# The tail of a windowed attention: slots in operand order, the last result in two parts, additions on GpSimd, fewer identity products

**Profiler page.** The page is one execution under the profiler, slowest core; times in us unless marked ns, Lnnn a source line. Parts: engine busy times, 40 slices in busy tenths (PEclk is TensorE's granted clock), DMA queues, the critical chain, the costliest instruction groups (busy, mean ns, idle before and its releaser), DMA issues.

```text
span 362.6 us, 7357 instructions; the slowest of 8 cores (358.2 to 362.6 us)
## 1 busy us (share of the span) xinstructions
PE 321.9 (89%) x2615; PEld 187.2 (52%) x2615; DVE 271.7 (75%) x631; ACT 263.4 (73%) x777; POOL 236.3 (65%) x262
## 2 busy tenths in 40 slices
PE   4899898997999767889999998999899999997875
PEld 4895565665656545779333343534353435343434
DVE  2488867796877653574999878797889888988773
ACT  1058786767686654217846389999999999999992
POOL 6071777646653557205999806778787878787984
PEclk9999999999999999998999999999999999999999
DMA  5333020422203011103000000000000010000000
GB/s 141 121 62 88 4 45 3 85 37 48 48 10 56 3 31 31 31 0 87 2 0 23 0 2 23 3 22 16 22 16 22 15 24 14 22 17 23 14 4 29
DMA packets 9289, 11.26 MB, mean 31 GB/s; under 512 B 1562, under 2 KB 7332, under 8 KB 9252
## 3 DMA queue, kind: packets, MB, share of 16 engines
q1 hardware_dynamic: 8304, 10.24, 12.6%
q10 hardware_dynamic: 948, 0.55, 0.5%
HBM read 3.69 MB, written 1.06 MB: 13 GB/s over the span
## 4 chain that ended last, share of the span: by engine, by line
PE 39%; ACT 34%; DVE 20%; issue 3%; DMA 2%; SPq 1%; DVEq 0%
ACT junk L1315 13%; ACT z_ring L1327 8%; PE ps L766 6%; ACT big L1220 5%; PE ps L485 4%; PE ps L478 4%; PE ps L668 3%; PE ps L480 3%; PE ps L479 3%; DVE z_ring L1137 3%; DVE big L961 3%; DVE mx L960 3%; ACT big L1209 2%; DMA x_pix<-in_x 2%; PE ps L762 2%
## 5 line engine op out<-in xcount | busy, mean ns | idle before, releaser
L1469 POOL TENSOR_TENSOR acc<-z_ring,acc 128x512 f32<-128x512 f32 x69 | 87.9, 1274 | 23.2 <-ACT z_ring L1327 16.8
L1137 DVE SCALAR_TENSOR_TENSOR z_ring<-ps,ssq,rows_bc 128x256 f32<-128x256 f32 x208 | 86.3, 477 | 2.1 <-DVE ssq L1130 0.3
L1315 ACT ACTIVATE junk<-ps 128x256 f16<-128x256 f32 x208 | 80.8, 461 | 1.1 <-PE ps L824 0.9
L1327 ACT ACTIVATE z_ring<-z_ring 128x1024 f32<-128x1024 f32 x51 | 58.5, 1153 | 0.0
L1315 ACT ACTIVATION_READ_ACCUMULATOR junk<-ps 128x1 f32 x208 | 56.7, 285 | 0.0
L1408 POOL TENSOR_TENSOR big<-big,rz 128x512 f32<-128x512 f32 (+1 forms) x25 | 25.7, 1027 | 42.1 <-DVE rz L975 42.1
L821 PE MATMUL ps<-big,ot 128*128 128x512 f16 x104 | 39.5, 380 | 7.3 <-DVE z_ring L1137 7.3
L1459 POOL TENSOR_TENSOR z_ring<-w_taps,feat 128x512 f32<-128x512 f32 x20 | 27.1, 1376 | 19.7 <-ACT feat L1254 19.7
L822 PE MATMUL ps<-big,ot 128*128 128x512 f16 x104 | 39.4, 379 | 0.0
L969 DVE TENSOR_TENSOR big<-ps,big 128x256 f16<-128x256 f32 (+1 forms) x25 | 10.5, 419 | 31.2 <-ACT big L1226 31.2
L1220 ACT ACTIVATE big<-ps 64x512 f32<-64x512 f32 x49 | 28.7, 586 | 2.3 <-PE ps L638 2.0
(11 more groups left out here) (202 smaller groups left out, 808.7 us busy)
## 6 DMA issues: line engine op xcount, KB each, us to landing
z_ring<-z_ring SPq DMA_DIRECT2D x6, 256.0 KB, 4.0
ot_mix<-ot SPq DMA_DIRECT2D x16, 96.0 KB, 2.1
res_even<-z_ring SPq DMA_DIRECT2D x4, 256.0 KB, 4.0
out<-out_sb SPq DMA_DIRECT2D x8, 128.0 KB, 2.1
feat<-in_w_qkv SPq DMA_DIRECT2D x1, 768.0 KB, 8.9
w_taps<-taps_apart SPq DMA_DIRECT2D x12, 64.0 KB, 3.3
res_odd<-z_ring SPq DMA_DIRECT2D x3, 256.0 KB, 4.2
x_pix<-in_x ACTq DMA_DIRECT2D x4, 128.0 KB, 4.5
```

The source lines that it names most:

```text
L1137: last = V.scalar_tensor_tensor(z_ring[:, slot, u, at], ps[:, pair_bank(2 * p + u), at], ssq[:, slot, 2, n:n + 1], rows_bc[:, 0, :], ALU.m ...
L1315: last = A(junk[:, g % 4 * 2 + o, :], ps[:, pair_bank(g), o * C:(o + 1) * C], ACT.Square, accum_out=ssq[:, g // 2 % ZR, 0, n:n + 1])
L1327: A(z, z, ACT.Prelu, alpha=NEG_SLOPE).then_inc(S["l_ready"], 1)
L1469: G.tensor_tensor(acc[:, u, :], *terms, ALU.add).then_inc(S["l_added"], 1)
```

**Starting point.**

| | us |
|---|---|
| three runs, median (range) | 363.41 (362.53 to 364.05) |
| profiled execution, its time | 364.37 |
| profiled execution, span of its slowest core (all cores 358.2 to 362.6) | 362.6 |
| busy: TensorE, VectorE, ScalarE, GpSimd | 321.9, 271.7, 263.4, 236.3 |
| share of the chain that ended last: TensorE, ScalarE, VectorE | 39%, 34%, 20% |
| granted TensorE clock, 150 to 160, 160 to 165, 165 to 170 | 1.00, 0.67, 0.99 |

**Task.**

```python
def _L0_conv_ref(x, w_qkv, w_out, b_out, rel_h, rel_w):   # 8x8 windows, stride 4: 7x7 windows of 64 pixels
    win = x[:, Ai, Aj, :]
    ...
    attn = jax.nn.softmax(dots, axis=-1)                  # 8 heads
    out = jnp.einsum('bnwhlm,bnwmhd->bnwlhd', attn, v).reshape(B, nH, nW, L, C)
    out = jnp.einsum('bnwlc,oc->bnwlo', out, w_out) + b_out
    out = jnp.moveaxis(out.reshape(B, nH, nW, C, k, k), 3, -1)
    return jnp.zeros_like(x).at[:, Ai, Aj, :].add(out)    # overlapping windows are added
...
x = x + _L0_conv_ref(_gn(x), ...)
x = x + _L1_conv_ref(_gn(x), ...)   # nearest rows, depthwise taps of 7, layer norm, leaky relu, mean
```

**Modification.** After step 24's scores the last slots are written out by hand: sums of step 22, both remaining transposes (the last into the score bank), the values, then the output products of steps 21 and 22, the sums of 23 and 24, and their output products. The last block (64 of 512 columns) of the last band's result goes to another PSUM bank, is copied apart and moved by ScalarE's DMA queue; the other seven go as before. GpSimd adds the odd bands to the image, VectorE the even ones. The identity products before the second norm go from 24 to 20, those at the end from 3, 5 and 1 to 3 and 2.

```diff
-CLOCK_AT_END = {2: 3, 3: 5, 4: 1}
+CLOCK_AT_END = {2: 3, 3: 2}
...
+def turned_bank(t):
+    return S_BANK if t == ALL_STEPS - 1 else PT_BANK
...
@@ SyncE @@
-                sp.dma_start((res_even if b % 2 == 0 else res_odd)[b * 16:b * 16 + 32], res_sb[:, b % 2, :]).then_inc(moved[b % 2], 16)
+                at = slice(0, LATE_BLOCK * L) if b == BANDS - 1 else slice(0, BLOCKS * L)
+                sp.dma_start((res_even if b % 2 == 0 else res_odd)[b * 16:b * 16 + 32, :, at], res_sb[:, b % 2, at]).then_inc(moved[b % 2], 16)
...
@@ TensorE @@
             def turn_probs(t):
                 pe.wait_ge(S["p_scaled"], t + 1)
-                if t >= 1:
+                if t == ALL_STEPS - 1:
+                    pe.wait_ge(S["s_sub"], ALL_STEPS)
+                elif t >= 1:
                     pe.wait_ge(S["pt_copied"], t)
...
             def project_out_step(t):
...
+                            for p, q in zip(borders, borders[1:]):
+                                block = j + side + p
+                                late = block >= LATE_BLOCK
...
+                                ins = mm(ps[:, V_BANK if late else projection_bank(use), block * L:(block + q - p) * L], w[:, ci, side, :],
...
+                if t == ALL_STEPS - 2:
                     ins.then_inc(S["pj_ready"], 1)
+                elif t == ALL_STEPS - 1:
+                    ins.then_inc(S["last_blocks"], 1)
...
-            for t in range(LAST_SLOT + 1):
-                if t < ALL_STEPS:
-                    scores(t)
...
-            keep_clock(24)
+            sums(ALL_STEPS - 3)
+            turn_probs(ALL_STEPS - 2)
+            project_values(ALL_STEPS - 1)
+            turn_probs(ALL_STEPS - 1)
+            project_out_step(ALL_STEPS - 4)
+            project_out_step(ALL_STEPS - 3)
+            sums(ALL_STEPS - 2)
+            sums(ALL_STEPS - 1)
+            project_out_step(ALL_STEPS - 2)
+            project_out_step(ALL_STEPS - 1)
+
+            keep_clock(20)
             turn_image(1)
...
@@ VectorE @@
+                if t == ALL_STEPS - 1:
+                    invert(t)
                 if t in RESULT_SLOT:
                     copy_result(RESULT_SLOT[t], USES[RESULT_SLOT[t]])
                 rows_of_step(t)
+            for t in range(ALL_STEPS - 3, ALL_STEPS):
+                out_low(t)
+            copy_result(BANDS - 1, USES[BANDS - 1])
+            dve.wait_ge(S["last_blocks"], 1)
+            at = slice(LATE_BLOCK * L, BLOCKS * L)
+            V.tensor_tensor(res_sb[:, 0, at], ps[:, V_BANK, at], bias_map[:, at], ALU.add).then_inc(S["last_copied"], 1)
...
-            dve.wait_ge(moved[1], BANDS // 2 * 16)
-            for n in range(4):
-                ready = own.mark(to_x2(n, res_odd, x_pix))
-            dve.wait_ge(moved[0], (BANDS + 1) // 2 * 16)
-            dve.wait_ge(S["dve_own"], ready)
-            for n in range(4):
-                to_x2(n, res_even, x2).then_inc(S["x2_ready"], 1)
+            dve.wait_ge(moved[0], (BANDS + 1) // 2 * 16)
+            for n in range(4):
+                dve.wait_ge(S["x_odd"], n + 1)
+                if n == LATE_BLOCK // 2:
+                    dve.wait_ge(S["moved_last"], 16)
                 at = slice(2 * n, 2 * n + 2)
+                x = x2[:, at, :].rearrange("p k (a l) -> p k a l", a=A4)
+                V.tensor_tensor(x, res_even[:].rearrange("p a (k l) -> p k a l", k=BLOCKS)[:, at], x, ALU.add).then_inc(S["x2_ready"], 1)
...
@@ ScalarE @@
+            copy_probs(ALL_STEPS - 2)
+            copy_out(ALL_STEPS - 3)
+            copy_values(ALL_STEPS - 1)
+            copy_probs(ALL_STEPS - 1)
+            copy_out(ALL_STEPS - 2)
+            copy_out(ALL_STEPS - 1)
+            act.wait_ge(S["last_copied"], 1)
+            at = slice(LATE_BLOCK * L, BLOCKS * L)
+            act.dma_start(res_even[(BANDS - 1) * 16:(BANDS - 1) * 16 + 32, :, at], res_sb[:, 0, at]).then_inc(S["moved_last"], 16)
...
@@ GpSimd @@
+            pool.wait_ge(moved[1], BANDS // 2 * 16)
+            for n in range(4):
+                at = slice(2 * n, 2 * n + 2)
+                G.tensor_tensor(x2[:, at, :].rearrange("p k (a l) -> p k a l", a=A4),
+                                res_odd[:].rearrange("p a (k l) -> p k a l", k=BLOCKS)[:, at],
+                                x_pix[:, at, :].rearrange("p k (l a) -> p k a l", a=A4), ALU.add).then_inc(S["x_odd"], 1)
             pool.wait_ge(S["su_cv_ready"], 1)
             own(G.memset(tap_sel[:], 0.0))
```

More of the change, by code:

```diff
@@ L38 @@
 LAST_BAND_STEP = ALL_STEPS - NS
+LATE_BLOCK = BANDS - 1
 U_RING = 4
@@ L326, in build @@
             tok_turned tok_hi tok_ready u_0 u_1 u_2 u_3 u_first pj_ready pj_hi pj_copied pf_ready pf_hi pf_copied s_ready s_sub p_exp v_ready v_copied pt_ready pt_copied
-            p_sum p_inverse p_scaled at_ready at_hi_ready at_lo_ready res_cleared moved_even moved_odd x2_ready
+            p_sum p_inverse p_scaled at_ready at_hi_ready at_lo_ready res_cleared moved_even moved_odd moved_last last_blocks last_copied x_odd x2_ready
             ft_ready feat_act feat_dve nrm_ready nrm_inverse kn_ready knt_ready kn_hi_ready kn_lo_ready hi_ready lo_ready
@@ L637, in turn_probs @@
                         hp, at = 2 * half + pair, (pair * 2 + half) * n * L
-                        ins = tr(ps[0:n * L, PT_BANK, hp * P:(hp + 1) * P], prob[:, t % 3, at:at + n * L], ident[:])
+                        ins = tr(ps[0:n * L, turned_bank(t), hp * P:(hp + 1) * P], prob[:, t % 3, at:at + n * L], ident[:])
                 ins.then_inc(S["pt_ready"], 1)
@@ L686, in project_out_step @@
                 use = USES[BANDS - 1]
-                o = ps[:, projection_bank(use), :]
                 if t == LAST_BAND_STEP:
                     pe.wait_ge(S["pj_copied"], use - 1)
+                at = ring_of(t).start * L
                 for side in range(2):
-                    ins = out_blocks(o, BANDS - 1, j, n, side)
-                if t == ALL_STEPS - 1:
+                    for ci in range(CH):
+                        for k, (w, of) in enumerate(((wo_hi, at_hi), (wo_hi, at_lo), (wo_lo, at_hi))):
+                            first = ci == 0 and k == 0
+                            borders = {0, n}
+                            if first and not (j == 0 and side == 0) and n > 1:
+                                borders.add(n - 1 if side else 1)
+                            if j + side < LATE_BLOCK < j + side + n:
+                                borders.add(LATE_BLOCK - j - side)
+                            borders = sorted(borders)
+                            for p, q in zip(borders, borders[1:]):
+                                block = j + side + p
+                                late = block >= LATE_BLOCK
+                                start = first and (j == 0 and side == 0 or block == LATE_BLOCK and side == 1)
+                                ins = mm(ps[:, V_BANK if late else projection_bank(use), block * L:(block + q - p) * L], w[:, ci, side, :],
+                                         of[:, ci, at + p * L:at + q * L], start=start,
+                                         stop=(side == 1 and ci == 1 and k == 2 and (t == ALL_STEPS - 1 or t == ALL_STEPS - 2 and not late)))
+                if t == ALL_STEPS - 2:
                     ins.then_inc(S["pj_ready"], 1)
+                elif t == ALL_STEPS - 1:
+                    ins.then_inc(S["last_blocks"], 1)
             for part in range(2):
@@ L697, in _ @@
                     project_first(part, n)
-            for t in range(LAST_SLOT + 1):
-                if t < ALL_STEPS:
-                    scores(t)
+            for t in range(ALL_STEPS):
+                scores(t)
                 if t == 0:
@@ L704, in _ @@
                     turn_taps()
-                if t >= ALL_STEPS:
-                    project_out_step(t - NS)
                 for band, n in PROJECTED.get(t, []):
                     project(band, n, USES[band, n])
-                if 2 <= t <= ALL_STEPS:
+                if t >= 2:
                     project_values(t - 1)
-                if 2 <= t < ALL_STEPS + 2:
                     turn_probs(t - 2)
-                if 3 <= t < ALL_STEPS + 3:
+                if t >= 3:
                     sums(t - 3)
-                if t in RESULT_SLOT and t < LAST_SLOT:
+                if t in RESULT_SLOT:
                     project_out(RESULT_SLOT[t], USES[RESULT_SLOT[t]])
-            keep_clock(24)
+            sums(ALL_STEPS - 3)
[9 more added lines that the diff above has]
+            keep_clock(20)
             turn_image(1)
@@ L1010, in copy_result @@
                     dve.wait_ge(S["su_bias_map"], 1)
-                V.tensor_tensor(res_sb[:, b % 2, :], ps[:, projection_bank(use), :], bias_map[:], ALU.add).then_inc(S["pj_copied"], 1)
+                at = slice(0, LATE_BLOCK * L) if b == BANDS - 1 else slice(0, BLOCKS * L)
+                V.tensor_tensor(res_sb[:, b % 2, at], ps[:, projection_bank(use), at], bias_map[:, at], ALU.add).then_inc(S["pj_copied"], 1)
```

(31 more changed lines are left out.)

**Forecast.** From the last attention steps to the second normalization one chain of waits, not a full engine, was taken to bound the kernel. Sum: 363.4 - 3.6 (attention's end) - 0.8 (kernel's end) = 359.0 us, range 357.4 to 361.2.

**Effect.** The kernel now needs 1.1% less time.

The changed kernel takes 359.77 us (median of 6 runs; the kernel before, run beside it, 363.24). The ratio is 0.9887 with a 95% interval of 0.9866 to 0.9909, so about 4.1 us less (3.3 to 4.9). One of the six runs, of 378.35 us, was a disturbed one and is left out of the ratio, which goes by the means of the others (359.10 against 363.24) and not by the medians.

A forecast was written before the change was run, and what follows sets the result against it.

The forecast's parts named there:

- the attention's end: Last attention steps to second normalization: result complete near 145.85 against 149.47, even additions near 150.6 instead of 154.32; 3.6 us.
- the kernel's end: Last sums on TensorE: ten identity passes took 1.11 us, eight removed give 0.9, counted as 0.8 us; inputs there by then.
- The forecast of the new order: Last attention steps: step 22's low half near 142.1 (1.6 us earlier), step 23's near 144.5, step 24's directly behind.
- The last part: Last band's result: the last block follows the first seven by 0.6 us, small, on its own queue, landing first.
- The odd additions on GpSimd: Before the second norm: four additions at about 1.3 us, done near 150.5, just when the move lands.
- the shift: Odd additions taken from VectorE (4.04 us there): alone gives nothing, but needed with the earlier result.
- The rival: GpSimd's strided reads over 3.2 us an addition, VectorE slowed, TensorE's clock falls: about 364.5 us; chance of slower 0.03.
- The identity products before the norm: TensorE before the second norm: the twenty products still reach to about the first addition; no separate gain counted.
- TensorE's clock: Before the second norm: a fall in the gap was named only within the rival's 364.5 us, not in the sum.

**Why the prediction was right in its main step and wrong in three smaller ones.**

The forecast was 359.0 us (357.4 to 361.2), a gain of 3.6 us at the attention's end and 0.8 us at the kernel's end. Measured were 359.77 us and a ratio of 0.9887, about 4.1 us. That the sum came so near is in part luck. At the attention's end the gain was 3.2 to 3.7 us, but from two errors against each other: the additions of the even bands started 13.65 to 13.91 us after step 24's maxima, where 14.1 was forecast, as the result's copy and its move were shorter, and the first of them then took 0.5 to 0.9 us longer than counted. At the kernel's end it was 0.45 in place of 0.8, and 0.2 came from a stretch in which nothing was forecast.

**The main cause.** The kernel is faster because the last two attention steps no longer take their rounds from TensorE over ScalarE and VectorE one after the other. With the new order alone (20 identity products before the second norm, but the last result in one part, both additions on VectorE, the old end) the kernel ran at 0.9906 (0.9875 to 0.9937) of the time before, and the stretch from step 24's scores to the second norm fell from 20.26 to 17.11 us, 3.15 us of the 3.2 to 3.7 that the whole change gives. The four identity products fewer don't explain it: at their pace four more would, by estimate, have ended at 150.4, and the first addition of the even bands, which the next step waits for anyway, ended at 150.45. With everything but the order, and 24 identity products, the ratio was 0.9964 (0.9946 to 0.9982), and the stretch 19.22 us. The parts don't add up, since without the new order the two-part result saves another wait: its first part doesn't wait for step 24's round. There the even additions started 1.3 us earlier than before, but the identity products ran on 1.2 us past the first of them, so 1.0 us is a lower bound of what the other parts give with the old order.

**The forecast of the new order** (the low half of step 22's output 5.6 us after step 24's maxima, the low halves of 23 and 24 together at 8.0, the result's copy at 9.4): right. On core 5 of the changed kernel, with full clock, they start 5.8 and 8.2 us after the maxima, and the copy at 9.55. The durations of the rows before, laid in the new program order, were enough.

**The last part** (one block of 64 columns, 0.6 us behind, small and landing first): misread and wrong. It holds two blocks, 128 columns of 512. Its copy takes 0.28 us and starts 0.48 us after the first part's. Its move of 64 KB took 3.8 us like the 192 KB on the other queue (core 0), and was issued 0.2 us later, so it lands later. Nothing was lost by that, as only the fourth even addition waits for it. The forecast gave the move the 4.0 us of the whole 256 KB; the 192 KB took 3.45 to 3.79 from issue to landing. With the result in one part (256 KB, 3.92 to 4.00) the even additions started 0.8 us later and the stretch was 0.25 us longer (17.05 against 16.80 on the mean of the cores with full clock).

**The odd additions on GpSimd** (about 1.3 us each, ready just as the move lands): mis-sized. Four took 5.95 to 6.00 us, 1.5 each; GpSimd's plain additions of this size take 1.27. These read the image with a stride, which no run here tests apart. On cores with full clock the move landed first, and the first even addition ran beside GpSimd's last odd one and took 1.14 to 1.55 us in place of 0.68. The Trainium skill, SBUF — State Buffer, section "Who interferes with whom", states that a VectorE instruction with two SBUF inputs contends with a GpSimd instruction that reads SBUF, and, in the section "SBUF: two separate sides", that whichever of the two starts first gets the shared pair of ports for its whole instruction. The trace agrees: the addition was long only where it began before GpSimd's last one was over, and on all four cores it ended 0.55 us after GpSimd's, whether it had begun 0.6 or 1.0 us before that. With the odd additions back on VectorE the same stretch took 16.83 us against 16.55 to 17.06, and the ratio was 0.9907 (0.9879 to 0.9935): GpSimd's help gave nothing that the times or the stretches show. The prediction said that the shift is needed with the earlier result; that held for the start of the even additions (14.41 us into the stretch without it, 13.65 to 13.91 with it), not for their end.

**The end** (eight passes of the identity fewer, 0.9 us, counted as 0.8): the step that failed. The sums do end 0.89 us earlier after the last convolution product (7.00 in place of 7.89), so the inputs were there. But I followed only TensorE's side. VectorE's last scaling moved forward into GpSimd's last addition, and took 0.87 us in place of 0.42. With the end alone changed the kernel ran at 0.9992 (0.9965 to 1.0019), too little to tell from none. With GpSimd's last addition made 0.7 us earlier, by leaving out the multiplication ahead of it, the scaling took 0.42 us again, and the time from the last sum to the end of VectorE's last addition 1.57 in place of 2.0. By the stretches the end is worth 0.45 us, not 0.8.

**The rival** (strided reads over 3.2 us an addition, 364.5 us): it didn't come, the additions took 1.5. Its second half, VectorE slowed beside GpSimd, is real, at 0.5 to 0.9 us. Its own terms (2.3 us more, 0.8 less) add up to 364.9, not 364.5.

**The identity products before the norm** (20 still reach the first addition): right. On core 3, with full clock, they end at 147.56, within the first even addition (146.80 to 148.01), and TensorE turns the first part at 148.07.

**TensorE's clock**, which the forecast's sum took as full: in the stretch before the norm it fell to 0.50 (1.2 GHz) for 3.4 us on some cores, at two places. The first is at 133 to 135, just before or across step 24's maxima: two cores of eight before, four after, two with the new order alone, none with the whole change but the odd additions on VectorE. Over all eight profiled kernels it stands on 4 of 24 cores with the old order and on 9 of 40 with the new one, so it goes with no part of the change that the runs show. The second is at 145 to 148, about where the identity products began: five cores of eight before, five with only the end changed, three with all but the order changed, and none of the 40 cores of the five kernels profiled with the new order. So the later fall goes with the old order. There the identity products ran slower, and the first turn of the image waited for them: on core 3 of the kernel before they ended at 154.18, the first even addition at 152.63, and the stretch took 20.83 us in place of 20.26. Each kernel was profiled in one execution, and what makes the clock fall is not shown. A fall in this stretch costs 0.5 to 1.6 us, more than some parts of the change, so the parts are compared here on cores without one.

**What stays open.** Between the first squares and the last convolution product the changed kernel is 0.25 us faster (138.94 to 139.04), in one step: it stands in all kernels that have the new end together with some other part, and not with the order alone (139.19 to 139.27) or the end alone (139.20 to 139.29). No run tells what it hangs on.

**What to carry to other kernels.**

Where steps pass round several engines and the work runs out, each engine's program order should follow the arrival of operands: two steps that go round together cost one round, and this can be counted ahead from the durations of the old rows. Before work is given to GpSimd, or moved forward in time, look at which VectorE instructions with two SBUF operands it will then stand beside. A part that gains in isolation on one engine's chain must be followed to the next engine's neighbours; at this kernel's end that took half of it back.

**What was not expected of the hardware.**

- The same VectorE `tensor_tensor`, two SBUF operands of 128x256 float32, took 0.42 us alone and 0.87 us when it started 0.14 us behind a GpSimd addition of 0.73 us; at 128x512 it took 0.68 alone and 1.14 to 1.55. One with an operand in PSUM took 0.42 us in all these kernels. The slowed ones ended at a fixed distance behind GpSimd's end, 0.27 to 0.28 us at 128x256 and 0.55 at 128x512, which is 0.13 to 0.15 less than they take alone. The Trainium skill's page SBUF — State Buffer calls the shared port an exclusive lock, in its section "Who interferes with whom"; the fixed distance here fits waiting for GpSimd's end.
- A quarter of the data on a second queue landed no sooner than the rest: on the eight cores of the changed kernel 64 KB took 3.46 to 3.75 us from issue and the 192 KB beside it 3.45 to 3.79. The 256 KB in one move took 3.92 to 4.00.
- TensorE's granted clock fell to 0.50 (1.2 GHz) for about 3.4 us on single cores and came back. On core 0 of the kernel before one fall began at 160.9; TensorE had been busy 4.2 us of the 5 from 155 to 160. Where a fall lay between the second norm's statistics and the first squares, that stretch took 54.15 us in place of 52.79, before and after the change alike.
